# Gathers written out singly from the full index table, and three strips of a repack loaded in two pieces each

### What is the reference?

```python
e = jnp.stack([tbl_0[ids[:, 0]], ..., tbl_25[ids[:, 25]]], axis=1)      # 2048 x 26 x 64
x = layer_norm(dense_t @ Wd.T, gd, bd)                                  # 2048 x 128
y = layer_norm(jnp.einsum('bnd,ed->bne', e, Ws), gs, bs)
y = layer_norm(jnp.einsum('bne,pn->bep', y, Wsi), gsi, bsi)             # 32 vectors of 128
T = jnp.concatenate([x[:, None, :], jnp.swapaxes(y, 1, 2)], axis=1)     # 33 vectors
Z = jnp.einsum('bnd,bmd->bnm', T, T)
Zflat = Z[:, TRIL_I, TRIL_J]                                            # 528 pairs
out = layer_norm(Zflat @ Wl.T, gl, bl) * mask                           # 512, 384 in use
h = jnp.concatenate([out, dense_t], axis=1)
h = relu(h @ W_top1 + b_top1); h = relu(h @ W_top2 + b_top2); y = h @ W_top3
```

### What was edited?

The gather loop is replaced by 16 blocks written out one after another, each gather reading its indices straight from the table of all indices, without the copy of 26 columns into a small tile; the wait for a free buffer is now made group by group. The index arithmetic is done for the first block alone and then for the rest, with a `memset` of 32 x 1024 values put between the two, and two small constants are loaded by ScalarE's queue. In the repack the strips of 31, 23 and 19 partitions are loaded as 16 + 15, 15 + 8 and 15 + 4, which makes 19 loads instead of 16.

```diff
-PACK_DMAS = len(STRIPS) + 2
+CUTS = {31: (16, 15), 23: (15, 8), 19: (15, 4)}
+PIECES = []
+for p0, q0, nq, step0, row0 in STRIPS:
+    done = 0
+    for n in CUTS.get(PROJ - p0, (PROJ - p0,)):
+        PIECES.append((p0 + done, n, q0, nq, step0, row0 + done))
+        done += n
+PACK_DMAS = len(PIECES) + 2
...
-        idx = [sb(f"idx{h}", [P, TILES], i32) for h in range(2)]
...
-            load(w_in[0], size_sb[:], size_c)
-            load(w_in[0], base_sb[:], base_c)
...
-                for p0, q0, nq, step0, row0 in STRIPS:
-                    sp.dma_start(packed[row0:row0 + PROJ - p0, step0:step0 + nq, :],
-                                 spill[par, 1 + q0:1 + q0 + nq, p0:PROJ].rearrange("q p n -> p q n")
+                for p0, n, q0, nq, step0, row0 in PIECES:
+                    sp.dma_start(packed[row0:row0 + n, step0:step0 + nq, :],
+                                 spill[par, 1 + q0:1 + q0 + nq, p0:p0 + n].rearrange("q p n -> p q n")
                                  ).then_inc(repacked, 16)
...
-            def gather(i, h):
-
-                wait(pool, rows_scaled, 8 * i + 4 * h - 4)
-                pool.tensor_copy(idx[h][:], idx_all[:, bass.ds((2 * i + h) * TILES, TILES)]).then_inc(idx_copied, 1)
-                pool.wait_ge(idx_copied, 2 * i + h + 1)
-                pool.nop(nofuse=True)
+            def gather(k):
+
+                h = k % 2
                 for v, (lo, hi) in enumerate(GROUPS):
+                    wait(pool, rows_scaled, 4 * (k - 2) + v + 1)
                     for t in range(lo, hi):
+                        at = k * TILES + t
                         pool.indirect_dma_start(
                             rows[h][:, t, :], None, table,
-                            bass.IndirectOffsetOnAxis(ap=idx[h][:, t:t + 1], axis=0)).then_inc(gathered[h][v], 16)
-
-            pool.wait_ge(ids_ready, 7)
-            gather(0, 0)
-            gather(0, 1)
-            with pool.Fori(1, PASSES) as i:
-                gather(i, 0)
-                gather(i, 1)
+                            bass.IndirectOffsetOnAxis(ap=idx_all[:, at:at + 1], axis=0)).then_inc(gathered[h][v], 16)
+
+            pool.wait_ge(first_ready, 6)
+            gather(0)
+            pool.wait_ge(ids_ready, 6)
+            for k in range(1, BLOCKS):
+                gather(k)
...
+            act.dma_start(size_sb[:], size_c).then_inc(w_in[0], 16)
+            act.dma_start(base_sb[:], base_c).then_inc(w_in[0], 16)
             act.wait_ge(zeroed, 8)
...
-            V.memset(packed[96:128, 0:LAST, :], 0.0).then_inc(zeroed, 1)
...
+            def row_numbers(lo, hi, done):
+                cut = slice(lo * TILES, hi * TILES)
+                raw, f, g, to = ids_raw[:, cut], ids_f[:, cut], ids_g[:, cut], idx_all[:, cut]
...
+            row_numbers(0, 1, first_ready)
+            V.memset(packed[96:128, 0:LAST, :], 0.0).then_inc(zeroed, 1)
             dve.wait_ge(zeroed, 7)
             V.memset(packed[ROW_ONE:ROW_ONE + 1, LAST, :], 1.0).then_inc(zeroed, 1)
...
+            row_numbers(1, BLOCKS, ids_ready)
```

More of the change, by code:

```diff
@@ L193, in build_program @@
         head_in = [sem(f"head_in{h}") for h in range(2)]
+        size_less = sem("size_less")
+        first_ready = sem("first_ready")
         ids_ready = sem("ids_ready")
-        idx_copied = sem("idx_copied")
         gathered = [[sem(f"gath{h}{v}") for v in range(4)] for h in range(2)]
@@ L993, in _, with by_tile, const @@
             V.memset(packed[64:128, LAST, :], 0.0).then_inc(zeroed, 1)
-            V.memset(packed[96:128, 0:LAST, :], 0.0).then_inc(zeroed, 1)
             V.memset(items[0][:, :, ITEMS - 1], 1.0).then_inc(zeroed, 1)
             V.memset(items[1][:, :, ITEMS - 1], 1.0).then_inc(zeroed, 1)
+            dve.wait_ge(w_in[0], 3 * 16)
+            V.tensor_scalar(last_sb[:], size_sb[:], -1.0, None, ALU.add).then_inc(size_less, 1)
+            def row_numbers(lo, hi, done):
+                cut = slice(lo * TILES, hi * TILES)
+                raw, f, g, to = ids_raw[:, cut], ids_f[:, cut], ids_g[:, cut], idx_all[:, cut]
+                def by_tile(t):
+                    return t.rearrange("p (c t) -> p c t", t=CHUNK_TILES)
+                def const(t):
+                    return t[:].unsqueeze(1).to_broadcast([P, 2 * (hi - lo), CHUNK_TILES])
+                V.tensor_scalar(f, raw, 0.0, None, ALU.is_lt).then_inc(done, 1)
+                dve.wait_ge(done, 1)
+                V.tensor_tensor(by_tile(g), by_tile(f), const(size_sb), ALU.mult).then_inc(done, 1)
+                dve.wait_ge(done, 2)
+                V.tensor_tensor(f, raw, g, ALU.add).then_inc(done, 1)
+                dve.wait_ge(done, 3)
+                V.tensor_scalar(g, f, 0.0, None, ALU.max).then_inc(done, 1)
+                dve.wait_ge(done, 4)
+                dve.wait_ge(size_less, 1)
+                V.tensor_tensor(by_tile(f), by_tile(g), const(last_sb), ALU.min).then_inc(done, 1)
+                dve.wait_ge(done, 5)
+                V.tensor_tensor(by_tile(to), by_tile(f), const(base_sb), ALU.add).then_inc(done, 1)
```

### What does the profiler show before the change?

The page is one execution under the profiler, slowest core; times in us unless marked ns, Lnnn a source line. Parts: engine busy times, 40 slices in busy tenths (PEclk is TensorE's granted clock), DMA queues, the critical chain, the costliest instruction groups (busy, mean ns, idle before and its releaser), DMA issues.

```text
span 641.4 us, 17562 instructions
## 1 busy us (share of the span) xinstructions
PE 531.4 (83%) x7251; PEld 399.9 (62%) x7251; DVE 369.1 (58%) x577; ACT 284.0 (44%) x632; POOL 409.3 (64%) x436
## 2 busy tenths in 40 slices
PE   3368778885998799889989998889898998897387
PEld 2246554563766578667757776568675876676275
DVE  7337765665776467656665767366845676553020
ACT  1223745534554455435634555355435554452121
POOL 4777777777777777777777777777777777200000
PEclk9668989896999899899989999989998999999879
DMA  7412211421142112421152115211421142003100
GB/s 199 162 24 61 60 28 26 115 65 26 25 111 59 36 29 63 96 47 29 28 125 53 29 27 121 58 25 29 111 67 26 29 98 74 20 2 89 38 0 1
DMA packets 61770, 37.04 MB, mean 58 GB/s; under 512 B 45569, under 2 KB 53633, under 8 KB 61441
## 3 DMA queue, kind: packets, MB, share of 16 engines
q1 hardware_dynamic: 48386, 22.31, 12.8%
q0 software_dynamic: 13312, 13.66, 11.1%
HBM read 27.01 MB, written 8.92 MB: 56 GB/s over the span
## 4 chain that ended last, share of the span: by engine, by line
PE 38%; SPq 21%; DMA 13%; POOL 10%; issue 6%; ACT 6%; DVE 5%; ACTq 0%; POOLq 0%
SPq L366 16%; POOL rows L389 10%; PE head_ps L485 9%; DMA spill<-pair_mem 6%; DMA packed<-spill 6%; PE head_ps L519 5%; PE u_ps L442 5%; PE z_ps L470 4%; SPq L362 4%; PE y_ps L459 4%; PE front_ps L410 2%; DVE y_sum L870 2%; PE front_ps L418 2%; PE y_ps L456 2%; ACT y_sq L686 2%
## 5 line engine op out<-in xcount | busy, mean ns | idle before, releaser
L389 POOL DMA_INDIRECT rows<-in_table,idx x416 | 405.3, 974 | 134.5 <-issue 121.4
L870 DVE TENSOR_REDUCE y_sum<-y_sq 128x32 f32<-128x1024 f32 x64 | 77.6, 1213 | 23.3 <-ACT y_sq L686 21.8
L442 PE MATMUL u_ps<-pat,rows_n 128*64 128x192 f32 (+4 forms) x1024 | 85.2, 311 | 0.0
L442 PEld LDWEIGHTS u_ps<-pat,rows_n 128*64 128x64 f32 x1024 | 72.1, 143 | 12.6 <-issue 10.4
L877 DVE TENSOR_TENSOR items<-y_ps,y_inv 128x1024 f32<-128x1024 f32 x64 | 78.4, 1224 | 2.6
L410 PEld LDWEIGHTS front_ps<-eye_sb,rows 128*128 128x128 f32 x208 | 23.4, 150 | 90.5 <-DMA rows<-in_table,idx 58.6
L860 DVE RECIPROCAL row_inv<-row_std 128x8 f32<-128x8 f32 (+1 forms) x64 | 12.4, 194 | 112.7 <-ACT row_std L669 112.7
L418 PE MATMUL front_ps<-gram,rows_t 128*128 128x128 f32 x416 | 61.5, 289 | 18.5 <-ACT rows_t L663 18.5
L686 ACT ACTIVATE y_sq<-y_ps 128x1024 f32<-128x1024 f32 x64 | 65.4, 1022 | 20.7 <-PE y_ps L459 20.4
L418 PEld LDWEIGHTS front_ps<-gram,rows_t 128*128 128x128 f32 x416 | 56.4, 201 | 27.0 <-ACT rows_t L663 23.8
L698 ACT ACTIVATE pair_mem<-z_ps 128x272 f32<-128x272 f32 x64 | 40.6, 635 | 71.3 <-PE z_ps L470 68.7
(11 more groups left out here) (122 smaller groups left out, 727.7 us busy)
## 6 DMA issues: line engine op xcount, KB each, us to landing
spill<-pair_mem SPq DMA_DIRECT2D x32, 272.0 KB
rows<-in_table,idx POOLq DMA_INDIRECT x416
dense_mem<-in_dense SPq DMA_DIRECT2D x4, 512.0 KB, 4.7
dense_mem<-in_dense SPq DMA_DIRECT2D x8, 256.0 KB, 3.6
head_mem<-in_wl SPq DMA_DIRECT2D x1, 1280.0 KB
w_sb<-in_w SPq DMA_DIRECT2D x1, 1280.0 KB, 6.9
packed<-spill SPq DMA_DIRECT2D x8, 124.0 KB
packed<-spill SPq DMA_DIRECT2D x8, 108.0 KB
```

The costliest lines, as they stand in the source:

```text
L389: pool.indirect_dma_start(rows[h][:, t, :], None, table, bass.IndirectOffsetOnAxis(ap=idx[h][:, t:t + 1], axis=0)).then_inc(gathered[h][v] ...
L442: ins = nc.tensor.matmul(u_ps[64 * x:64 * x + 64, par, (lo - b0) * PROJ:(hi - b0) * PROJ], rows_n[:, ch * CHUNK_TILES + t, :], pat[:, t, l ...
L870: V.tensor_reduce(out=y_sum[:], in_=y_sq[:], axis=AX, op=ALU.add).then_inc(y_summed, 1)
```

### What were the times without the change?

| what | value |
|---|---|
| time, median of 3 runs (lowest to highest) | 642.12 us (638.62 to 643.46) |
| the profiled execution: its time, its span | 643.24 us, 641.4 us |
| busy PE / POOL / DVE / ACT | 531.4 / 409.3 / 369.1 / 284.0 us |
| gathers: count, mean of one, idle before them | 416, 974 ns, 134.5 us |
| weight loads of the transposes of gathered rows: idle before them, of that until rows landed | 90.5 us, 58.6 us |
| five passes from 215.45 to 551.58 us: length of each, PE busy in each | 66.3 to 67.9 us, 59.7 to 62.3 us |
| in the same five passes ScalarE idle until the strips landed | 26.9 us, 5 times |
| the last group of gathered rows: transposed by PE at | 557.48 us |

### What happened to the run time?

The edit saved 3.6% of the run time.

The changed kernel takes 618.19 us (median of 4 runs, 616.59 to 619.27) where the kernel before takes 640.73 us (median of 4 runs, one more than in the table of the kernel before): a ratio of 0.9644 with a 95% interval of 0.9596 to 0.9692. The profiled execution went from a span of 641.4 us to 615.7 us, 25.7 us less.

What follows compares the result with a forecast made beforehand. GpSimd's gathers and the repack stopping ScalarE were taken to bound a pass almost evenly. From 642 us, 14 for the earlier last gather, 8 for the last repack and 2 of slack gave 618 us, 8 in 10 between 608 and 630.

Steps and rivals of the forecast that it cites:

- Two limits stood almost level: In a pass, GpSimd's gathers and the repack that stops ScalarE in slot 3 were said to bound it almost evenly.
- The copies cost 11 us: GpSimd's index copies at 16 block starts, 0.7 us each with the longer gap, were to save 11 us when removed.
- the earlier start brings 3 us: Index arithmetic on 26 columns first should issue the first gather near 5.3 us instead of 8.43, 3 us earlier.
- the last gather comes 14 us sooner: On GpSimd, removed copies and the earlier start together were to bring the last gather some 14 us earlier.
- Writing the gathers out costs little: Gathers outside the loop already ran at the pace of those inside, so little cost was expected from writing them out.
- the danger that was named: GpSimd fetching 416 written-out gathers could add 0.1 us each, giving 660 us or more; slower by over 1% had 0.04.
- The odd strips drain slowly: In the repack, odd-sized strips were read as draining slowly; cut, loading should take about 8.5 us instead of 17.
- TensorE can follow a pace of 65.5 us a pass: TensorE, busy 60 to 62 us of a pass, was said to keep up with gathers at 65.5 us.
- The last repack gives 8 us: Cutting the strips was to take 8 us from the last repack, which nothing hides.
- the slack behind the last gather: Slack before the last transposes, after the last gather, was counted as a gain of 2 us.

### Why was the prediction right?

The main cause: two limits of nearly the same length set a pass of 67 us, the gathers of GpSimd and the repack (the loads that bring the pair products back from DRAM in strips) for which ScalarE stops, and the change shortened both. Cutting the strips alone took the kernel from 641.45 us to 630.5 us; the new gathers alone, with the early start, gave 637.2 us; both together, 618.2 us against 640.7 us. Singly they win 11.0 and 4.3 us, together 22.5, so about 7 us exist only when both are done.

- *Two limits stood almost level.* Right. With the gathers changed alone, the last one started 12.7 us earlier than in the kernel before, but its rows were used only 4.5 us earlier (552.99 for 557.48 us), since ScalarE still stood 59.0 us in 8 waits for the strips. With the cuts alone that wait was gone, and GpSimd with its issue made up 82% of the chain of waits; its copies then set the pace.
- *The copies cost 11 us and the earlier start brings 3 us, so the last gather comes 14 us sooner.* Right in cause, and the size is in part luck. The last gather came 15.2 us sooner: 3.15 us at the first gather and 12.1 us behind it. The sum counts the first copy twice, as one of 16 copies and within the 3 us of the start; only 15 copies, some 10.6 us, stand behind the first gather. That put 0.7 us too much into the forecast; gathers that ran 1.3 us shorter in sum, which nothing forecast and no run explains, more than made up for it. With the copy put back into the changed kernel the time rose by 10.8 us to 628.95 us. A copy takes 0.22 us, but the gather behind it starts 0.77 us later instead of 0.30 us.
- *Writing the gathers out costs little.* Right, and with it falls the danger that was named, 0.1 us more a gather. No row gave those 0.1 us, and 42 us more less 8 us on 642 us is 676 us, where 660 us or more was named. The median gather took 947 ns in the loop and 944 ns written out, with 0.30 us of issue in both.
- *The odd strips drain slowly; cut, the repack takes 8.5 instead of 17 us.* Right, and the runs gave the reason that the prediction left open. A strip of 31, 23 or 19 partitions runs on one DMA engine: the rate falls to 23 to 25 GB/s while they drain, a packet of 1 KB every 43 ns. The three hold 292 such packets, by that rate 12.6 us of the 17.2 us from first issue to landing. Cut to 16 + 15, 15 + 8 and 15 + 4 they spread over up to 16 engines and the transfers end about 8 us after the first issue. Cut into as many pieces, but 17 + 14, 17 + 6 and 17 + 2, the repack took 13.9 us and the kernel 624.9 us: being smaller is not enough. On the page of the profile, packets under 512 B rise by 560 with the change and fall by 384 with the pieces of 17: in each of 8 passes 73 in place of 3 and 25 in place of 73, if every engine of a load adds one and a piece of 17 has one engine. The Trainium skill states a rule for it (DMA: Bandwidth & Descriptors, section "Why a DMA increments its semaphore by 16 and not by 1": the largest number up to 16 that divides the slowest dimension on both sides). The traces agree: 560 and 384 are the counts that this rule gives.
- *TensorE can follow a pace of 65.5 us a pass.* The pace was a little slower, 66.3 us (a gather every 1.276 us from the first to the last, 52 a pass), because some gathers run longer, up to 2.45 us; TensorE, busy 59 to 62 us in 66, followed it; the chain of waits is GpSimd's until 511.78 us.
- *The last repack gives 8 us and the slack behind the last gather 2 us.* Measured 7.4 and 2.6 us. The 7.4 is a little under what the transfer won (about 9 us), because another thing now ends last there: ScalarE finishes the head of the pass before at 582.77 us, over 1 us after the strips have landed.

### What carries over to other kernels?

When two waits stand level, removing either shows only a fraction of its worth: read from the trace what the other one would hold the pass to, and change both before judging. A load whose outer dimension is a prime over 16 (here 17, 19, 23 and 31) can run on a single DMA engine; a flat rate near 24 GB/s, a later DMA held at issue for microseconds and a low count of small packets give it away, and here it was cured by pieces of 16, 15, 8 and 4, not by pieces as such. On an engine that issues back to back, a small copy costs its own time plus the gap until the next instruction gets going, here 0.7 us a block for an instruction of 0.22 us.

### What did the runs show of the hardware?

- Loads queued behind a slow one are held at issue: with the whole strips the fourth and fifth loads took 4.03 and 3.25 us to issue, though they are not the slow ones alone (the fifth has 15 partitions). After the cuts no strip took over 0.55 us to issue in any pass; of the two whole rows loaded behind the strips, one took 1.62 us once.
- Gathers got ahead of their use almost without waiting for a buffer: with the gathers changed alone GpSimd was done 14.7 us before its last rows were used and had waited 0.6 us for buffers, where more had been expected.
